# Choosing layer 0's experts in two groups of batches rather than three

### Which function is being tuned?

```python
scores = sigmoid(xf @ gate_w.T)
_, sel = top_k(scores + expert_bias, 2)
top_scores = take_along_axis(scores, sel, axis=-1)
order = argsort(sel.reshape(-1), stable=True)          # by expert
routed_in = xf[order // 2] * top_scores.reshape(-1)[order][:, None]
h = square(relu(grouped_mm(routed_in.bf16, w_up.bf16)))
routed_out = grouped_mm(h.bf16, w_down.bf16)
shared_out = square(relu(xf @ shared_w_up.T)) @ shared_w_down.T
out = combined(routed_out, order).reshape(-1, 2, 256).sum(1) + shared_out
x = x + tanh(g_ffn[0]) * out
```

### What does the change do?

Batches 4 to 7 of layer 0 become one group. The group of batches 4 and 5 is no longer chosen, counted, scaled and scattered in the attention stage; all four batches are, in the experts' stage. Batches 4 to 6 are still normalised, turned and multiplied with the router in the attention stage, and `SOON` has the value 4 as before, so that the steps of that work stay where they were. The first group, batches 0 to 3, is unchanged.

```diff
@@ packed_attention
     more_turns = set()
-    SOON = route.choose_groups[-2][0]
+    SOON = route.choose_groups[-2][1]
     for b0 in range(0, route.cfg.last, 2):
...
@@ the table of the layers
-JOINED, HALVES = [(0, 2), (2, 4), (4, 5), (5, 8)], [(0, 4), (4, 6), (6, 8)]
+JOINED, HALVES = [(0, 2), (2, 4), (4, 5), (5, 8)], [(0, 4), (4, 8)]
```

### What did one profiled run look like?

The page is one execution under the profiler, slowest core; times in us unless marked ns, Lnnn a source line. Parts: engine busy times, 40 slices in busy tenths (PEclk is TensorE's granted clock), DMA queues, the critical chain, the costliest instruction groups (busy, mean ns, idle before and its releaser), DMA issues. The chain is left out here.

```text
span 1947.2 us, 28250 instructions
## 1 busy us (share of the span) xinstructions
PE 1721.2 (88%) x9431; PEld 1251.7 (64%) x9431; DVE 1090.9 (56%) x3250; ACT 681.5 (35%) x1747; POOL 258.6 (13%) x277
## 2 busy tenths in 40 slices
PE   6899788799898999999397879999789998989787
PEld 5666556577575578887276558887556665655564
DVE  5988766577775532232177552013357777776554
ACT  5877733544443111111142212221134333344221
POOL 2100230310202200000603110000210001010222
PEclk9999889999999999999798889999999999999898
DMA  8852033211113234543343855334221111110452
GB/s 241 267 183 94 16 118 90 58 34 35 53 52 107 78 122 157 157 155 121 117 135 102 318 190 189 116 120 167 68 66 41 41 42 52 31 50 14 144 154 76
DMA packets 170927, 212.91 MB, mean 109 GB/s; under 512 B 17081, under 2 KB 137507, under 8 KB 170659
## 3 DMA queue, kind: packets, MB, share of 16 engines
q1 hardware_dynamic: 159730, 183.57, 29.5%
q0 software_dynamic: 10496, 27.28, 4.4%
q10 hardware_dynamic: 560, 0.27, 0.0%
HBM read 148.95 MB, written 57.92 MB: 106 GB/s over the span
## 5 line engine op out<-in xcount | busy, mean ns | idle before, releaser
L788 POOL DMA_INDIRECT slots_in<-f_xn,f_slot x88 | 85.2, 968 | 508.6 <-DVE f_slot L562 484.8
L3506 PE MATMUL r_bank<-r_w,r_hT 128*128 x624 | 139.4, 379 | 1.7 <-DVE r_hT L3650 1.7
L3506 PEld LDWEIGHTS r_bank<-r_w,r_hT 128*128 128x128 f32 x624 | 118.3, 190 | 23.8 <-issue 8.5
L1347 PEld LDWEIGHTS a_t<-kept_ident,a_probs 128*128 128x128 f32 x768 | 83.7, 142 | 66.9 <-issue 45.0
L1498 ACT ACTIVATE a_probs<-a_s,a_negmax 128x512 f32<-128x512 f32 x128 | 86.9, 685 | 101.7 <-DVE a_negmax L1746 101.6
L1331 PE MATMUL a_s<-a_kT,a_qT 64*128 64x256 f32 (+1 forms) x512 | 110.0, 528 | 11.2 <-ACT a_probs L1498 6.2
L3591 DVE TENSOR_TENSOR r_y<-r_bank,r_b_row 128x256 f32<-128x256 f32 (+1 forms) x27 | 14.7, 543 | 176.8 <-PE r_bank L3506 176.5
L3121 PE MATMUL r_bank<-r_xgT,r_firsts 128*128 128x256 f32 x512 | 113.2, 379 | 0.0
L1347 PE MATMUL a_t<-kept_ident,a_probs 128*128 128x128 f32 x768 | 107.4, 282 | 6.5 <-ACT a_probsT L1521 3.6
L2283 DVE CUSTOM_DVE_ANT_0 a_s<-a_s,a_mask_bias 128x256 f32<-128x256 f32 x256 | 100.7, 457 | 20.9 <-PE a_s L2110 20.7
L1746 DVE TENSOR_REDUCE a_negmax<-a_s 128x1 f32<-128x512 f32 x128 | 82.3, 685 | 50.3 <-PE a_s L1331 47.6
(11 more groups left out here) (424 smaller groups left out, 3425.7 us busy)
## 6 DMA issues: line engine op xcount, KB each, us to landing
r_firsts<-in_f_w SPq DMA_DIRECT2D x27, 1024.0 KB, 5.1
r_firsts<-in_f_w SPq DMA_DIRECT2D x46, 512.0 KB, 4.4
slots_in<-a_zeros SPq DMA_DIRECT2D x8, 2048.0 KB
half_in<-a_zeros SPq DMA_DIRECT2D x8, 1024.0 KB
r_w<-in_f_w SPq DMA_DIRECT2D x8, 1024.0 KB
a_share_of<-shares_out SPq DMA_DIRECT2D x28, 256.0 KB, 3.9
r_xg<-slots_in SPq DMA_DIRECT2D x28, 256.0 KB, 3.3
slots_out<-r_y SPq DMA_DIRECT2D x28, 256.0 KB
```

Source lines behind the costliest of these rows:

```text
L788: pool.indirect_dma_start(self.slots_in[:, :], bass.IndirectOffsetOnAxis(ap=self.slot[:, c, tile:tile + 1], axis=0), src, None).then_inc(s ...
L1347: last = nc.tensor.transpose(bank[:, n * P:(n + 1) * P], src, ident[:, :])
L3506: last = nc.tensor.matmul(d_bank[:, t * D:(t + 1) * D], hT[:, j % 2, m, t * P:(t + 1) * P], slots.second[:, bass.ds(e, 1), m, :], start=(m ...
```

### How long did it take before?

| | |
|---|---|
| time, median of 3 runs | 1948.63 us (1945.04 to 1950.83) |
| the profiled execution | 1948.96 us, span 1947.2 us |
| TensorE matmuls busy | 1721.2 us (88%) |
| VectorE busy | 1090.9 us (56%) |
| ScalarE busy | 681.5 us (35%) |
| GpSimd busy | 258.6 us (13%) |

### Did it help?

Change in run time: +0.41%.

| | before | after |
|---|---|---|
| median, 33 runs each | 1947.76 us (1941.39 to 1955.71) | 1956.18 us (1951.56 to 1964.10) |
| ratio | | 1.0041, 95% interval 1.0032 to 1.0051 |
| the profiled execution | 1948.96 us, span 1947.2 us | 1955.01 us, span 1953.3 us |

The changed kernel is 0.41% slower. By the ratio that is 8.0 us (6.2 to 9.9), and the forecast range of 1950.5 to 1960.0 holds the time.

The account below looks back on a forecast made before the run. The prediction took TensorE to stand after the shared expert, waiting for loads behind GpSimd's scatters. The cost of 8.9 us less the seam's 1.6 gave 7.3, taken as 6.5: 1955.1 us, 8 times in 10 between 1950.5 and 1960.0.

Parts of the forecast that it names:

- The two terms: Experts' stage of layer 0: ScalarE's added scaling activations, 3.3 us more, and GpSimd's eight added scatters, about 10.3 us more.
- its two paths: Experts' stage: TensorE ends the shared expert near 309; sorted rows' loads start at about 311.9, holding TensorE until about 314.5.
- The seam: Layer 0, attention's end to experts' stage: removing the count returns some 1.3 us, the choosing 0.3 us; gain 1.6 us.
- Then 0.8 us too much: Attention's tail: cost taken as 6.5 us instead of 7.3, since the choosing may have held back more than counted.
- The scalings: ScalarE before the shared expert's eighth relu: 16 activations instead of 8, moving slots, first scatter and TensorE 3.3 us later.
- The scatters: GpSimd in the experts' stage: 16 scatters instead of 8, about 10.3 us more; loads start at about 311.9, not 298.30.
- The step that was mis-sized: TensorE at the shared expert's end: finishes near 309, then stands until about 314.5 for the load; cost 8.9 us.
- The strongest other way: Attention's tail: choosing on VectorE delays last outputs by some 6 us and scatters run faster; kernel near 1946 us.

### Why was the prediction right?

The prediction was of the right sign and size: it added 6.5 us to the 1948.63 us that it started from and put the changed kernel at 1955.1 us. The kernel took 1956.18 us, 8.0 us over the kernel before by the ratio (6.2 to 9.9). The two terms that it named are the cause, but one of its two paths was much too short, and the total did not suffer only because both paths end at the same moment.

**The main cause.** In layer 0's experts' stage, the second group's work doubled in a place with little room. TensorE turns the first sorted rows 57.0 us after the stage's first matmul, and 48.5 us before the change. ScalarE's eight more scalings stand ahead of the shared expert's eighth relu, and so hold back the slots, TensorE and the first scatter. GpSimd's eight more scatters hold back the loads of the sorted rows: they start 13.2 us later. Between their start and the first turn lay 7.5 us before and 2.8 us after, so 4.7 us of slack are used up and 8.5 us are left. In the kernel before, the scatters of batches 4 and 5 had cost nothing that is seen: they ran right at the start of the experts' stage, and GpSimd was idle for 18 us behind them.

The runs that show it: with only eight more scalings added to the kernel before it took 7.4 us more (ratio 1.0038, 1.0023 to 1.0053). With the scaling moved behind the relus the changed kernel was 1.9 us over the kernel before (1.0010, 0.9993 to 1.0027), and TensorE waited 2.8 us for the load. With half of its scatters left out it was 3.1 us over (1.0016, 0.9999 to 1.0034), and nobody waited for the load. Both intervals reach down to no difference, but in the traces the first turn was still 2.4 and 4.7 us late. With both undone it was 3.9 us under (0.9980, 0.9967 to 0.9993), so no other part of the change has a cost that is seen. With only eight more scatters added, the kernel before took 9.3 us more (1.0048, 1.0030 to 1.0065), but there TensorE did not wait for the load; it was held up by outputs that VectorE took late, told of at the end, and by the lower clock.

The prices do not simply add. Put into the kernel before one at a time, the two cost 7.4 + 9.3 = 16.7 us, and the whole change cost 8.0. Taken out of the changed kernel one at a time they give back 6.1 and 4.9 us, and 11.9 together, which also has 1.8 us of the hold that the kernel before had. The traces suggest why, though no run tests it alone: the hold stands ahead of TensorE and of the scatters alike, and the two paths meet at the first turn.

**The seam.** Predicted: taking the count out of the end of the attention gives back 1.3 us, and the choosing 0.3 us. Measured: 1.2 us between the last logits' copy and TensorE's next start (1.76 us became 0.59). For the choosing, from ScalarE's last but one copy of heads to its last one it was 6.15 us and became 5.98, so 0.2 us. From there to the logits' copy nothing moved (4.59 us in both).

**Then 0.8 us too much.** The prediction took another 0.8 us off for what the choosing might have held back beyond that. There was nothing to take; the term of the sum without it, 7.3 us, lies nearer to the 8.0.

**The scalings.** Predicted: 3.3 us more on ScalarE, and slots, scatters and TensorE as much later. Measured: 6.48 us and not 3.29, and TensorE's wait for the slots is 5.91 us and not 2.56, so 3.35 us. But counted from the stage's first matmul, TensorE goes on, and the first scatter starts, only 2.2 us later, because the matmuls ahead of the wait ended 1.1 us sooner (24.0 us after the first one, 25.15 before). From 260 to 262 the granted clock was 0.83 there and 0.50 in the kernel before. This gain is not shown to be the change's: the kernel before with eight more scatters, which has the same code up to there, ended these matmuls after 24.2 us.

**The scatters.** Predicted: 10.3 us more for eight, and loads 13.6 us later. Measured: 16 take 21.0 us where 8 took 11.0, so 10.0 us, and the loads start 13.2 us later (54.2 us after the stage's first matmul, 41.0 before). That the sum fits so well is in part luck: it is 2.2 + 10.0 us and 0.9 us that nobody had counted, as the loads started 3.15 us behind the last scatter's end and not 2.23.

**The step that was mis-sized.** Predicted: TensorE ends the shared expert near 309 and stands until the load lands near 314.5. In the trace it does not stand there. Its shared expert ends at 314.6, 8.5 us late and not the 3.3 us that the prediction had. The 8.5 us are the 2.2 us above, 2.0 us at the lower clock, a second wait of 2.2 us and 2.0 us behind it. The prediction had left out what a wait does to TensorE's clock: after the wait of 5.9 us the granted clock is 0.50, that is 1.2 GHz, and the next 24 matmuls take 7.43 us and not 5.45. It had also left out the second wait, for outputs that VectorE took late; behind it the granted clock is 0.50 again from about 308.5 to 311.9, and the last 24 matmuls take 7.23 us where half of the 10.52 us of before is 5.3. That the first of these matters is shown by the kernel before with eight more scalings alone: a hold of 3.2 us more made the first pair 5.9 us later. The Trainium skill says in "TensorE: Matmul & The Clock Gate", Part 1, that the array's clock has two levels, 1.2 and 2.4 GHz, and goes by how busy TensorE has lately been; by that rule the trace agrees, with 7.43 against 5.45 us for the same matmuls.

**Why the total was right all the same.** The scatters' chain, which was sized well, ends at the same moment. In the run with the scaling moved, where TensorE really waited for the load, the first turn came 2.4 us behind the loads' start (predicted: 2.6). So in the changed kernel the load would have let TensorE go on at about 314.0 (an estimate: 311.6 + 2.4); TensorE came at 314.4, and at the second pair it did wait 0.73 us for the load. Had the scatters' chain been shorter, the prediction would have been too low: with half of the scatters left out the first turn is 4.7 us late, where the prediction's way gives 3.3.

**The strongest other way.** It was that the choosing in the attention's tail had held back the last outputs by 6 us. That fell: the removed choosing moved them by 0.2 us.

### What carries over to other kernels?

When work is moved into a stage because an engine "is free" there, follow each queue that it passes to the point where the bottleneck engine meets it: here ScalarE's scalings stood in order ahead of a relu that TensorE needed, and GpSimd's serial scatters ended in a load with about 5 us of slack. Work that sits in front of a long idle time may cost nothing, as the scatters of batches 4 and 5 did with 18 us behind them; look at what it is moved away from, too. Where two chains meet at one point, their prices need not add, so undo both together as well as each alone. A wait put on TensorE costs more than its length when the granted clock falls during or behind it; price it from a stretch of the same matmuls at the lower clock.

### What did the runs show of the hardware that was not expected?

**The clock.** The same 24 matmuls took 5.45 us at the full clock and 7.13 to 8.10 us where the clock had fallen. It fell behind each of the three waits of 5.7 to 5.9 us. A wait of 2.56 us was followed by the full clock in the kernel before and by 0.50 in the one with eight more scatters, and one of 2.23 us by 0.50 in the changed kernel, so the length of the wait alone does not tell.

**A late release under a long row of scatters.** In the three kernels that send 16 scatters in a row in this stage, VectorE was released late in the shared expert's last outputs: its waits there were 3.45 us in the changed kernel, 4.83 us with the scaling moved and 4.83 us with eight more scatters in the kernel before. In the four with 8 scatters the same waits were 1.5 to 1.7 us. The profile names TensorE or something remote as the releaser, and TensorE's matmuls had by its record been done for some time: in the changed kernel the 24 had ended at 305.11, and VectorE took their outputs at 306.31 and 310.65. In all three the last late release comes 2.2 to 2.3 us after the end of the last scatter (in the changed kernel 310.65 and 308.45). Why this happens was not tried and stays open. In the changed kernel it decides little, at most the 0.4 us between 314.0 and 314.4, since the scatters' chain ends at about the same time; in the kernel with eight more scatters it is part of the 9.3 us. The Trainium skill, "DMA: Bandwidth & Descriptors", section "Issuing engine by pattern", lists GpSimd as the engine that issues indirect transfers; no run here tried another.
